# Query/key/value projections and causal attention merged into one block, with v kept on chip and value products issued in pairs

## What was changed

`qkv` and `attention` become `qkv_attention`. Its weights are loaded during the adapter. The projections go chunk by chunk, and first passes of attention on chunks that have come back from HBM are put between them: none in the first two chunks, 16 in each of the other six, so that 96 first passes (6 units of 16) come ahead of the second pass, where it was 48. v is copied into SBUF with 17 columns a head (16 and a column of ones) and stays there; scratch for it in HBM is gone. The stacks of q and k are no longer two whole groups but rings of 10 and 12 chunk slots, loaded one chunk at a time as slots come free. The probability tiles lie where x was. The value products are issued for two quads at a time. The PSUM bank for the combination and the turned maxima is dropped; both take turns in the ring of the first pass, which goes from three banks to four.

```diff
+                sp.dma_start(keep["w_qk"][:], D["w_qk"].rearrange("(k p) n -> p k n", p=P)).then_inc(keep["wqkv_in"], 16)
+                sp.dma_start(keep["w_v"][:], D["w_v"].rearrange("(k p) n -> p k n", p=P)).then_inc(keep["wqkv_in"], 16)
...
+    R1B, R2B, RPQ = 4, 3, 4
+    NPB, NRB = 6, 3
+    KSL, QSL = 12, 10
...
-        even = min(3 + 1.34 * u, u + LEAD) if u < NU - left else u + LEAD - (LEAD - 1) * (u - NU + left) / left
+        even = min(AHEAD + 1.2 * u, u + LEAD) if u < NU - left else u + LEAD - (LEAD - 1) * (u - NU + left) / left
...
+    AFTER_QK = [[PER * (c - 2) + 3 * idx + y for y in range(3)] if c >= 2 else [] for c in range(NC) for idx in range(4)]
+    AFTER_V = [[PER * (c - 2) + 12 + j] if c >= 2 else [] for c in range(NC) for j in range(4)]
...
+    def k_slot(G, c):
+        return (G * NC + c) % KSL
+
+    def q_slot(ph):
+        return ph % QSL
...
-        qs = [m.sb(f"s6_qs{i}", [P, NC, GH * TC], BF16) for i in range(NB)]
-        ks = [m.sb(f"s6_ks{i}", [P, GH, L], BF16) for i in range(NB)]
-        vh = [m.sb(f"s6_vh{i}", [P, TT, P]) for i in range(NB)]
-        pt = [m.sb(f"s6_pt{i}", [P, GH, TC]) for i in range(RPQ)]
+        qs = m.sb("s6_qs", [P, QSL, GH * TC], BF16)
+        ks = m.sb("s6_ks", [P, KSL, GH * TC], BF16)
+        v = m.sb("s6_v", [P, TT, NH, VC])
+        pt = [keep["xt_mem"][:, i * GH * TC:(i + 1) * GH * TC].rearrange("p (h n) -> p h n", h=GH) for i in range(RPQ)]
+        parts = [ks[:, NC + i, 0:3 * TC].rearrange("p (a n) -> p a n", a=3) for i in range(KSL - NC)] + [
+            qs[:, NC + i, 0:3 * TC].rearrange("p (a n) -> p a n", a=3) for i in range(QSL - NC)]
+        rest = [m.sb(f"s6_rest{i}", [P, TC]) for i in range(NRB)]
...
-        p_misc = m.ps("s6_p_misc", [P, TC])
-        p_c = p_misc[:].rearrange("p (j h d) -> p j h d", j=JT, h=GH)
-        p_mT = p_misc[0:UT, 0:P]
-
-        const_step, ones_set = S("const_step"), S("ones_set")
-        chunk_in = [S(f"chunk_in{c}") for c in range(NC)]
-        stack_in, stack_next = S("stack_in"), S("stack_next")
+        p_in = p_2 + [p_oT]
...
+                def write_parts(n):
+                    c, t = n // 4, TORDER[n % 4]
+                    sp.wait_ge(low_ready, n + 1)
+                    for part in range(3):
+                        at = 2 - part if t // 2 else part
+                        sp.dma_start(D["qk"].rearrange("(s h a d) n -> s a h d n", s=2, h=NH, a=3)[
+                            t // 2, at, (t % 2) * 8:(t % 2 + 1) * 8, :, c * TC:(c + 1) * TC],
+                            parts[n % NPB][:, part, :]).then_inc(qk_out[n % NPB], 16)
+                def load_q(ph):
+                    G, c = ORDER[ph]
+                    for row, times in ((0, 3), (3, 2), (5, 1)):
+                        sp.dma_start(qs[row * DH:(row + times) * DH, q_slot(ph), :].rearrange("r (h n) -> r h n", h=GH),
+                                     source[0, 0:times * DH, G * GH:(G + 1) * GH,
+                                            c * TC:(c + 1) * TC]).then_inc(q_in[q_slot(ph)], 16)
+
+                def load_k(G, c):
+                    for row, times in ((0, 3), (3, 2), (5, 1)):
+                        sp.dma_start(ks[row * DH:(row + times) * DH, k_slot(G, c), :].rearrange("r (h n) -> r h n", h=GH),
+                                     source[1, (3 - times) * DH:3 * DH, G * GH:(G + 1) * GH,
+                                            c * TC:(c + 1) * TC]).then_inc(k_in[k_slot(G, c)], 16)
...
+                for c in range(NC):
+                    for idx in range(3):
+                        write_parts(4 * c + idx)
+                    for idx in range(2):
+                        n = 4 * c + idx
+                        sp.wait_ge(qk_out[n % NPB], 48 * (n // NPB + 1))
+                    load_q(c)
+                    load_k(0, c)
+                    write_parts(4 * c + 3)
+                    if sent < len(EARLY) and (c - 1) * PER > END[sent] * UT + 5:
+                        send_maxima(sent)
+                        sent += 1
...
+                def project_qk(n):
+                    c, t = n // 4, TORDER[n % 4]
+                    if c:
+                        pe.wait_ge(v_taken, n - 3)
+                    for k in range(KD):
+                        mm = nc.tensor.matmul(p_in[n % 4][:], w_qk[:, k, t * P:(t + 1) * P],
+                                              xt[:, k, c * TC:(c + 1) * TC], start=k == 0, stop=k == KD - 1)
+                    mm.then_inc(qk_mm, 1)
+
+                def project_v(t):
+                    pe.wait_ge(rest_ready, t + 1)
+                    for k in range(KD):
+                        mm = nc.tensor.matmul(p_in[t % 4][:, 0:DM], xt[:, k, t * P:(t + 1) * P],
+                                              w_v[:, k, :], start=k == 0, stop=k == KD - 1)
+                    mm.then_inc(v_mm, 1)
...
-                def values(j):
-
-                    u, x = QUADS[j]
-                    ph, G, Q, g = UNITS[u]
-                    off = x * P if g == Q else 0
-                    if g == 0 and x == 0:
-                        pe.wait_ge(oT_taken, ph + 1)
-                    cuts = GH * sum(1 for v, y in QUADS[:j] if UNITS[v][3] == UNITS[v][2])
-                    for hh in range(GH):
-                        if g == Q:
-                            pe.wait_ge(cut, cuts + hh + 1)
-                        else:
-                            pe.wait_ge(exp_ready, R2B + GH * j + hh + 1)
-                        mm = nc.tensor.matmul(p_oT[hh * VW:(hh + 1) * VW, off:TC], vh[G % NB][:, 4 * g + x, hh * VW:(hh + 1) * VW],
-                                              pt[j % RPQ][:, hh, off:TC], start=g == 0 and x == 0, stop=g == Q and x == 3)
-                    mm.then_inc(pv_done, 1)
-
...
+                def values(pair):
+
+                    for j in pair:
+                        u, x = QUADS[j]
+                        ph, G, Q, g = UNITS[u]
+                        off = x * P if g == Q else 0
+                        if g == 0 and x == 0:
+                            pe.wait_ge(oT_taken, ph + 1)
+                        cuts = GH * sum(1 for w, y in QUADS[:j] if UNITS[w][3] == UNITS[w][2])
+                        for hh in range(GH):
+                            if g == Q:
+                                pe.wait_ge(cut, cuts + hh + 1)
+                            else:
+                                pe.wait_ge(exp_ready, R2B + GH * j + hh + 1)
+                            mm = nc.tensor.matmul(p_oT[hh * 32:hh * 32 + VC, off:TC], v[:, 4 * g + x, G * GH + hh, :],
+                                                  pt[j % RPQ][:, hh, off:TC], start=g == 0 and x == 0,
+                                                  stop=g == Q and x == 3)
+                        mm.then_inc(pv_done, 1)
...
+                for n in range(4 * NC):
+                    if n == 8:
+                        pe.wait_ge(const_step, 4)
+                    project_qk(n)
+                    for x in AFTER_QK[n]:
+                        first_pass(x)
+                        if x in EARLY:
+                            turn_maxima(EARLY[x])
+                    if n % 4 == 3:
+                        for t in range(n - 3, n + 1):
+                            project_v(t)
+                            for x in AFTER_V[t]:
+                                first_pass(x)
+                                if x in EARLY:
+                                    turn_maxima(EARLY[x])
+                pe.wait_ge(v_taken, TT)
+                pe.wait_ge(v_set, 1)
...
-                            values(j - 1)
+                        if hh == 3 and j % PAIR == 0 and j:
+                            values(range(j - PAIR, j))
...
+                for n in range(4 * NC):
+                    act.wait_ge(qk_mm, n + 1)
+                    if n >= NPB:
+                        act.wait_ge(qk_out[n % NPB], 48 * (n // NPB))
+                    nc.scalar.copy(parts[n % NPB][:, 0, :], p_in[n % 4][:]).then_inc(hi_ready, 1)
+                    act.wait_ge(rest_ready, n + 1)
+                    nc.scalar.copy(parts[n % NPB][:, 1, :], rest[n % NRB][:]).then_inc(mid_ready, 1)
+                    if n % 4 == 3:
+                        for t in range(n - 3, n + 1):
+                            act.wait_ge(v_mm, t + 1)
+                            nc.scalar.copy(v[:, t, :, 0:DH],
+                                           p_in[t % 4][:, 0:DM].rearrange("p (h d) -> p h d", h=NH)
+                                           ).then_inc(v_taken, 1)
...
+                for n in range(4 * NC):
+                    for x in AFTER_QK[n][:1]:
+                        row_max(x)
+                    dve.wait_ge(hi_ready, n + 1)
+                    if n >= NRB:
+                        dve.wait_ge(low_ready, n - NRB + 1)
+                    nc.vector.tensor_tensor(rest[n % NRB][:], p_in[n % 4][:], parts[n % NPB][:, 0, :],
+                                            ALU.subtract).then_inc(rest_ready, 1)
```

(181 more changed lines are left out.)

149 lines of the change are left out of this document (75 added, 74 removed).

## What the kernel has to compute

```python
x = layernorm(x + mixer(x))        # projections, convolution, state-space scan
x = layernorm(x + adapter(x))      # base product and a chosen low-rank expert
# third block: 16 heads of 16, causal, over 4096 positions
Q, K, V = x @ W_Q.T, x @ W_K.T, x @ W_V.T
attn = where(causal, einsum('bhqd,bhkd->bhqk', Q, K) / sqrt(16), -inf)
y = einsum('bhqk,bhkd->bhqd', softmax(attn), V)
x = layernorm(x + y @ W_O.T)
x = layernorm(x + expert_ffn(x))   # eight experts, one for each token
```

## The kernel as it stood

| What | us |
|---|---|
| median of three runs | 3826.99 |
| the profiled execution's own time | 3819.64 |
| its span | 3817.6 |
| TensorE matmul busy in the span | 3161.7 (83%) |
| VectorE busy | 2758.2 (72%) |
| ScalarE busy | 2027.3 (53%) |
| row maxima, line 1471, 2304 instructions | 1331.2 |
| exponentials, line 1456, 2304 instructions | 1145.1 |
| value products, line 1392, 4608 instructions | 581.1 |

### One profiled run, no edit

How to read it: one execution, slowest core, us unless ns; L and a number is a source line. 1 busy time by engine, 2 the same in 40 slices (tenths; PEclk the granted TensorE clock), 3 DMA queues, 4 the chain that set the end, 5 groups by cost and what they waited for, 6 DMA issues and landing times. The chain is left out here.

```text
span 3817.6 us, 47750 instructions
## 1 busy us (share of the span) xinstructions
PE 3161.7 (83%) x14200; PEld 1290.3 (34%) x14201; DVE 2758.2 (72%) x4493; ACT 2027.3 (53%) x4033; POOL 1126.3 (30%) x915
## 2 busy tenths in 40 slices
PE   7866777777777686599999999999999999629993
PEld 2222222222224453122233333333333223526662
DVE  6659999999995532589988888888887765433335
ACT  6775555555552132155676777777777777202121
POOL 1008888888883124300001000010000001240003
PEclk8877888888888897599999999999999999759997
DMA  3230111111103127700003200140000000641013
GB/s 138 100 115 22 43 34 33 44 33 44 33 25 113 51 99 203 138 4 2 4 3 57 41 2 4 22 73 4 2 2 4 2 3 5 236 145 32 30 33 99
DMA packets 156249, 198.58 MB, mean 52 GB/s; under 512 B 33219, under 2 KB 110277, under 8 KB 154549
## 3 DMA queue, kind: packets, MB, share of 16 engines
q1 hardware_dynamic: 147460, 166.24, 15.5%
q0 software_dynamic: 8624, 30.28, 2.8%
HBM read 114.55 MB, written 81.53 MB: 51 GB/s over the span
## 5 line engine op out<-in xcount | busy, mean ns | idle before, releaser
L1471 DVE TENSOR_REDUCE s_mx<-s_p 128x1 f32<-128x512 f32 (+3 forms) x2304 | 1331.2, 638 | 354.0 <-PE s_p L1364 184.8
L1456 ACT ACTIVATE s_pt<-s_p 128x512 f32<-128x512 f32 (+3 forms) x2304 | 1145.1, 566 | 591.5 <-PE s_p L1375 587.3
L1361 PE MATMUL s_p<-s_ks,s_qs 96*128 96x512 bf16 (+3 forms) x2304 | 843.7, 373 | 103.6 <-DMA s_qs<-s_m_parts 36.0
L1375 PE MATMUL s_p<-s_qs,s_ks 99*128 99x512 bf16 (+3 forms) x2304 | 820.6, 364 | 12.8 <-ACT s_pt L1456 12.6
L587 PE MATMUL s_p_y<-s_hC,ident 128*128 128x512 f32 x1024 | 555.8, 696 | 145.0 <-POOL s_hC L432 144.9
L539 DVE TENSOR_TENSOR_SCAN s_h<-s_p_dA,s_state,s_h 128x512 f32<-128x512 f32 x512 | 615.2, 1264 | 25.1 <-ACT s_p_dA L480 14.3
L432 POOL TENSOR_TENSOR s_hC<-s_h,s_rep 128x2048 f32<-128x2048 f32 x128 | 577.4, 4517 | 146.0 <-PE s_p_y L587 75.3
L1342 POOL TENSOR_SCALAR_AFFINE_SELECT s_pt<-s_pt 128x128 f32<-128x128 f32 x512 | 149.7, 292 | 1554.5 <-ACT s_pt L1456 1536.4
L1392 PE MATMUL s_p_oT<-s_pt,s_vh 128*32 128x512 f32 (+3 forms) x4608 | 581.1, 572 | 0.3
L480 ACT ACTIVATE s_p_dA<-s_delta,s_A 128x512 f32<-128x512 f32 x512 | 346.6, 689 | 361.3 <-DVE s_h L539 360.4
L1361 PEld LDWEIGHTS s_p<-s_ks,s_qs 96*128 96x128 bf16 x2304 | 222.5, 97 | 821.0 <-DVE s_mx L1471 655.2
(11 more groups left out here) (218 smaller groups left out, 2584.3 us busy)
## 6 DMA issues: line engine op xcount, KB each, us to landing
qk<-s_parts SPq DMA_DIRECT2D x96, 128.0 KB
sz<-s_sz SPq DMA_DIRECT2D x32, 256.0 KB, 2.6
u<-s_u SPq DMA_DIRECT2D x32, 256.0 KB, 2.8
delta<-s_delta SPq DMA_DIRECT2D x32, 256.0 KB, 2.0
s_delta<-delta SPq DMA_DIRECT2D x32, 256.0 KB, 3.4
s_u<-u SPq DMA_DIRECT2D x32, 256.0 KB, 3.8
s_sz<-sz SPq DMA_DIRECT2D x32, 256.0 KB, 4.1
yz<-s_yz SPq DMA_DIRECT2D x32, 256.0 KB, 2.3
```

The lines of the kernel that those rows point to most:

```text
L1361: mm = nc.tensor.matmul(p_1[x % R1B][:, 0:w], qs[buf][0:SR, Q, at:at + P], ks[buf][0:SR, hh, kc * TC:kc * TC + w], start=True, stop=not last)
L1375: mm = nc.tensor.matmul(p[:, off:TC], ks[buf][0:SR + 3, hh, t * P:(t + 1) * P], qs[buf][0:SR + 3, Q, hh * TC + off:(hh + 1) * TC], start=T ...
L1456: nc.scalar.activation(pt[j % RPQ][:, hh, off:TC], p_2[k % R2B][:, off:TC], ACT.Exp, scale=DH ** -0.5).then_inc(exp_ready, 1)
L1471: nc.vector.reduce_max(mx[:, ph % 2, hh * 4 + i, kc:kc + 1], p_1[x % R1B][:, 0:w], AXX).then_inc(s1_taken, 1)
```

## Forecast, written ahead of the run

TensorE was taken to bound steady attention, but not the stretch between projection and it. From 3827 us, 87 for the border and 45 for pairs were subtracted: 3695 us, 8 in 10 between 3630 and 3755.

## On the chip

Run time went down by 4.0%.

The changed kernel takes 3668.81 us, median of four runs (3668.16 to 3673.44), where the kernel before took 3823.19 us in the same comparison: a ratio of 0.9596 (95% interval 0.9576 to 0.9616), 154 us less. The profiled execution's span is 3667.2 us, 150.4 us under the one before.

What follows compares the result with a forecast made beforehand.

Steps and rivals of the forecast that it cites:

- second term: Steady attention: value products issued in pairs halve 576 changes between the two kinds; 72 us at most, 45 us counted.
- The border, 87 forecast: Between projection and steady attention: the change removes the gap in TensorE's work, together 87 us.
- the step that added idle time and a low clock up: From 1500 to 1620 us: 62 us idle goes, and 58 us busy takes some 33 at full clock; together 87.
- The reasons that the step gave: At the border: v skips HBM, weights are there when the block begins, first passes lie between projections while loads pass.
- the wait of 30.1 us ahead of the first passes: Before attention's first tiles: TensorE waits 30.1 of 66.1 us for v to come back from HBM.
- The price of a turn: Score passes to value products and back: 0.11 + 0.14 = 0.25 us; 288 x 0.25 = 72 us at most.
- the step that took only some 27 of 72 us off: Steady attention: sixteen passes in a row press on the three banks ScalarE empties, so 45 us counted, not 72.
- its way to slower: Steady attention: longer value blocks starve VectorE and ScalarE, 0.65 us a pair, 187 us, giving 3902 us; slower 0.04.
- TensorE as the limit of the steady part: Steady attention: TensorE is the limit, passes before and after a quad's value products following one another without a gap.

## Looking back

### Why the prediction was right in its total and wrong in its second term

The forecast was 3695 us, 3630 to 3755; measured were 3668.81 us, 154 us less than before. It had two terms, 87 us at the border between projections and attention and 45 us from issuing value products in pairs. The first was right in size, the second was wrong, and two terms that were not in the sum took its place. That the total fits is in this part luck.

**The main cause.** In the profiled executions 82.8 us of the gain lie at the border, from the first projection to the first copied sum of value products, where TensorE stood still or ran at a low clock before: loads and first passes of attention now go on under the projections (37.9 us), and maxima no longer queue behind loads (26.5 us when moved alone in the kernel before). Another 63.1 us, from the first copied sum to the last, come from giving VectorE's row maxima a fourth PSUM bank (29.6 us of this stretch when taken away, with value products issued for one quad at a time) and a larger head start under the projections (31.2 us when taken away). Pairs are worth 3.7 us, which is within the noise.

**The border, 87 forecast, 82.8 measured.** TensorE's busy time from 1500 to 1620 us rose from 58.0 to 110.7 us, and the granted clock from between 0.50 and 0.62 to between 0.74 and 1.00, as the step that added idle time and a low clock up had it. What the clock gave apart from the idle time no run isolates. The reasons that the step gave hold in part. With loads and first passes put behind the projection loop again the kernel took 3706.75 us, so overlap is worth 37.9 us. In the kernel before, with only one set of maxima sent ahead of the loads of the last four of eight chunks, the time fell to 3795.60 us, 26.5 us less, and the border was 36.4 us shorter. So up to 36 us of what the merge brought there was a place in a queue: three transfers of 4 KB stood behind 28 loads on SyncE, some of whose issues took 9 to 12 us each. The prediction had read that wait, and its place behind the loads, in the trace, but gave the whole gap to the merge. It put the wait of 30.1 us ahead of the first passes down to v coming back from HBM. With v in SBUF but no overlap TensorE still waited 12.0 us there, so at most 18 us of it are v, the weights loaded early and the joined blocks together, which no run separates. The border as a whole is only 9.1 us shorter there (182.5 us with the maxima moved in the kernel before, 173.4 us in the changed kernel without overlap), as 96 first passes ahead of the second pass then take 50.4 us, where 48 took 34.2. The Trainium skill, DMA: Bandwidth & Descriptors, "Anatomy of one DMA — SWDGE (gpsimd) path", says that a wait for a semaphore happens on the issuing sequencer before dispatch, not in the DMA engines. The trace of the kernel before agrees: SyncE itself waited 13.5 us for the first set of maxima to be ready, and the loads behind that wait were issued only when the set was sent.

**The pairs, 45 forecast, 3.7 measured.** The price of a turn, TensorE's change from score passes to value products and back, was right at 0.25 us: it measured 0.24 us over 288 turns in the kernel before (69.1 us) and 0.23 us over 148 turns in the changed one (34.4 us). The Trainium skill, TensorEngine Tiling (Array Packing), "Key Properties", says that a change of tiling mode drains TensorE. The trace agrees that each change to the products in 32-column tiles and back costs time; that it is a drain no run here shows. What failed is the step that took only some 27 of 72 us off for sixteen passes in a row, which press on the three banks that ScalarE empties. In the changed kernel pairs save 70.6 us in turns over the whole of attention behind the border, and lose 69.1 us between passes. In 800 us of it the second pass waited 286 times for ScalarE's banks, and 8 times with one quad at a time. So the time hardly shows the pairs: with one quad at a time the changed kernel took 3672.47 us. And pairs alone, put into the kernel before with its three banks and three probability tiles, cost 76 us: 3898.09 us. That is the danger that the prediction named as its way to slower, TensorE waiting for the banks of VectorE and ScalarE behind value blocks of twice the length. It is real; the changed kernel has a fourth bank for the first pass and a fourth probability tile, and which of the two spares it more no run tells.

**What was not in the sum.** The prediction began with TensorE as the limit of the steady part, passes following one another without a gap. It read that from one quad of full width. Over 800 us of the kernel before the passes lost 40.5 us to gaps, and weight loads waited 600 times for row maxima. With one quad at a time in both, the changed kernel took 3707.29 us with three banks for the first pass and 3672.47 us with four: the fourth bank is worth 34.8 us. The diff has it, in one digit, and the prediction gave it no term. Nor did it price the head of 96 first passes in place of 48, followed by 1.2 units of first passes to one of second in place of 1.34: with the old head and ratio the changed kernel took 3692.40 us, 23.6 us more. In the kernel before VectorE was 90% busy (180 of 200 us) from 1700 to 1900 us. What it does under the projections it need not do there, which fits, though 10 of the 31 us that this stretch grew by are TensorE's own time for 48 passes.

**What the sum leaves.** The effects taken one at a time, 26.5 + 37.9 + 34.8 + 23.6 + 3.7 us, make 126.5 of 154.4 us. They were measured against two different kernels and need not add up. The remaining 28 us were not isolated; v kept in SBUF is among them, and no run tried it alone.

### What to carry to other kernels

A cost per switch, however well measured, is worth only what the other engines let TensorE keep: before work is grouped in longer runs, ask how many buffers each consumer has for the longer run, and read that from gaps over some hundred microseconds with all tile widths, not from one full tile. When a large change pays, look for the small parts in its diff that can be had alone: here one set of maxima moved in a queue gave 26.5 us to the kernel before, and a fourth buffer in the changed one 34.8 us. And where an engine is near its limit in one stage and idle in the stage ahead, moving its work over the border is a gain even if no engine does less.

### What was not expected of the hardware

- A change between score passes and value products cost TensorE 0.23 to 0.24 us there and back (69.1 us over 288 turns, 34.4 us over 148), nearly the same with 8 matmul instructions between the two changes as with 16.
- The issue of a load on SyncE took 0.44 us at 1540 us, and three issues took 8.6 to 11.7 us between 1544 and 1582 us, at a DMA share of 1.07 from 1540 to 1580 us; three transfers of 4 KB that stood behind them in SyncE's order went out at 1596 us.
- With three banks for four, in the ring that first passes, combinations and turned maxima share, the same tiles took 34.8 us more with one quad at a time, though VectorE is busy for 88% and 90% of the time (176.1 and 179.0 of 200 us from 2000 to 2200).
